# A graph-attention pass with 214 steps and 400 rounds of counts in place of 216 and 405

### What is the reference?

```python
# layer 0, for each edge: message of its source under its relation, score, softmax over the destination
msg_t = sum over r of einsum('ei,hio->eho', where(etype == r, h_t[src], 0), rel_weight[r])
msg_h = exp_map_zero(msg_t)
diff_t = log_map_zero(mobius_add(h_hyper[src], -h_hyper[dst]))
score = leaky_relu(einsum('ed,ehd->eh', diff_t, attn_vec[etype]))
alpha = exp(score - segment_max(score, dst)[dst]); alpha = alpha / segment_sum(alpha, dst)[dst]
w = alpha * 2.0 / (1.0 - C * sum(msg_h * msg_h) + EPS)
mid = segment_sum(w * msg_h, dst) / (segment_sum(w, dst) + EPS)
x = layernorm(x + exp_map_zero(mean over heads of log_map_zero(project_to_ball(mid))))
# layers 1 to 3: scaled segment sums of x[src] over dst, and the other way round
```

### What does the change do?

The number of steps becomes 214 and that of rounds 400. They were derived from the 432 items and the 1620 items of counts; those arrays, their layout on 108 partitions and the 27 blocks stay. The columns and rounds left out hold no edges. The last block has six steps and ten rounds, so the loops and two waits are cut to these ends.

```diff
-STEPS = COLS // S
+STEPS = 214
-ROUNDS = CITEMS // STEP
+ROUNDS = 400
-PER = ROUNDS // BLOCKS
+PER = CITEMS // STEP // BLOCKS
...
 def rounds_of(t):
-    return range(t * PER // BS, (t + 1) * PER // BS) if 0 <= t < STEPS else range(0)
+    return range(t * PER // BS, min((t + 1) * PER // BS, ROUNDS)) if 0 <= t < STEPS else range(0)
...
-                for k in range(PER // FLUSH):
+                for k in range(min(PER // FLUSH, FLUSHES - b * (PER // FLUSH))):
...
-                dve.wait_ge(products, 2 * BS * (b + 1))
-                dve.wait_ge(qd_ready, BS * (b + 1))
+                dve.wait_ge(products, 2 * min(BS * (b + 1), STEPS))
+                dve.wait_ge(qd_ready, min(BS * (b + 1), STEPS))
```

More of the change, by code:

```diff
@@ L57 @@
 TURNS = 8
-assert ITEMS >= -(-E // PAIR) + NT - 1 and ITEMS - (NT - 1) < PAIR_ROWS + 1
-assert CITEMS >= -(-E // P) + WINS - 1 and EP - E >= P
-assert COLS % BLOCK == 0 and ROUNDS % BLOCKS == 0 and ROUNDS % FLUSH == 0 and PER % FLUSH == 0
+assert STEPS * S >= 2 * (-(-E // PAIR) + NT - 1) and STEPS <= BLOCKS * BS and STEPS % 2 == 0
+assert ROUNDS * STEP >= -(-E // P) + WINS - 1 and ROUNDS <= BLOCKS * PER and EP - E >= P
+assert ITEMS - (NT - 1) < PAIR_ROWS + 1 and COLS % BLOCK == 0 and ROUNDS % FLUSH == 0 and PER % FLUSH == 0
 NODE = D + 1 + R * H
```

### What did one profiled run look like?

How to read it: one execution, slowest core, us unless ns; L and a number is a source line. 1 busy time by engine, 2 the same in 40 slices (tenths; PEclk the granted TensorE clock), 3 DMA queues, 4 the chain that set the end, 5 groups by cost and what they waited for, 6 DMA issues and landing times. The chain is left out here.

```text
span 1807.2 us, 33910 instructions
## 1 busy us (share of the span) xinstructions
PE 1328.3 (73%) x9910; PEld 1076.4 (60%) x9917; DVE 1486.8 (82%) x3361; ACT 858.2 (47%) x1704; POOL 1027.6 (57%) x1124
## 2 busy tenths in 40 slices
PE   2354526787887787887877777777777777688987
PEld 1122215666666666666666666666666664278977
DVE  6467755799999999999899999999999978845555
ACT  3765643454445545544455554445555443213540
POOL 1164347777777777777777777777777730000000
PEclk9687865699989999999899999999999978989989
DMA  4265566655566566565656566666666642900000
GB/s 106 13 238 209 240 264 172 176 172 172 173 176 173 176 174 177 172 175 169 175 165 176 173 177 174 176 177 173 181 180 175 176 97 96 371 1 2 2 2 19
DMA packets 95725, 279.91 MB, mean 155 GB/s; under 512 B 33626, under 2 KB 37695, under 8 KB 90870
## 3 DMA queue, kind: packets, MB, share of 16 engines
q0 software_dynamic: 56640, 165.84, 34.3%
q1 hardware_dynamic: 34786, 110.86, 16.2%
q10 hardware_dynamic: 4128, 1.05, 0.4%
HBM read 192.96 MB, written 84.71 MB: 154 GB/s over the span
## 5 line engine op out<-in xcount | busy, mean ns | idle before, releaser
L863 POOL DMA_INDIRECT att_ring<-message_table,l_msg_col x864 | 931.8, 1078 | 277.5 <-issue 260.3
L896 PE MATMUL att_part<-att_val,att_oh 128*128 128x265 f32 x1728 | 500.4, 438 | 184.6 <-ACT att_oh L1008 145.6
L896 PEld LDWEIGHTS att_part<-att_val,att_oh 128*128 128x128 f32 x1728 | 345.8, 210 | 278.8 <-ACT att_oh L1008 197.9
L961 ACT CAST att_windows<-att_cnt 128x500 f32 x405 | 232.5, 574 | 581.7 <-PE att_cnt L916 571.0
L886 PE MATMUL att_xd<-l_node,att_ohT 128*128 x1728 | 249.0, 289 | 32.3 <-issue 26.5
L1083 DVE TENSOR_TENSOR att_val<-att_ring,att_ex 128x1056 f32<-128x1056 f32 x216 | 269.7, 1249 | 0.9
L886 PEld LDWEIGHTS att_xd<-l_node,att_ohT 128*128 128x128 f32 x1728 | 221.7, 201 | 40.3 <-issue 40.1
L916 PE MATMUL att_cnt<-att_cell_h,att_lane_h 128*128 128x100 bf16 x1620 | 221.3, 268 | 0.0
L1072 DVE TENSOR_TENSOR g_sums<-g_sums,att_part 128x265 f32 x432 | 183.2, 424 | 39.9 <-PE att_part L896 26.8
L916 PEld LDWEIGHTS att_cnt<-att_cell_h,att_lane_h 128*128 128x128 bf16 x1620 | 145.5, 116 | 34.6 <-issue 9.4
L1008 ACT CAST att_oh<-att_oh 128x512 f32<-128x512 bf16 x216 | 142.8, 662 | 11.1 <-PE att_part L896 11.1
(11 more groups left out here) (354 smaller groups left out, 1808.2 us busy)
## 6 DMA issues: line engine op xcount, KB each, us to landing
matrix<-att_windows SPq DMA_DIRECT2D x81, 525.0 KB
message_table<-tab_row SPq DMA_DIRECT2D x25, 1476.0 KB, 6.1
tail_matrix<-matrix SPq DMA_DIRECT2D x8, 1950.0 KB, 17.2
att_ring<-message_table,l_msg_col POOLq DMA_INDIRECT x864, 3.5
tail_matrix<-matrix SPq DMA_DIRECT2D x2, 1975.0 KB, 27.6
att_brk<-breaks SPq DMA_DIRECT2D x27, 64.5 KB
rows<-prep_f SPq DMA_DIRECT2D x2, 816.0 KB
prep_w<-in_L_gnn_rel_weight ACTq DMA_DIRECT2D x2, 512.0 KB, 6.9
```

The costliest lines, as they stand in the source:

```text
L863: pool.indirect_dma_start(out=ring[:, t % RING, j, :], out_offset=None, in_=g.msg_dram[:, :], in_offset=bass.IndirectOffsetOnAxis(ap=g.msg ...
L896: m = pe.matmul(part[j][:, 0:OUTC], oh32[:, p % 2, 2 * j + h, :], val[:, p % 2, 2 * j + h, :], start=(h == 0), stop=(h == 1))
L961: act.copy(windows[:, bass.ds(at, BANKW)], cnt[r % 2][:, 0:BANKW]).then_inc(evacuated, 1)
```

### How long did it take before?

| what | value |
|---|---|
| median of 3 runs | 1805.66 us (1799.1 to 1808.07) |
| the profiled execution | 1809.14 us, span 1807.2 us |
| PE busy | 1328.3 us (73%) |
| DVE busy | 1486.8 us (82%) |
| ACT busy | 858.2 us (47%) |
| POOL busy | 1027.6 us (57%) |
| granted TensorE clock, mean | 0.896 |

### What did the forecast say?

The prediction took VectorE and GpSimd to bound the attention pass at once. Two steps of 5.6 us give 11.2 us, taken as 12 us with a share of slower last steps, for 1794 us, range 1786 to 1801.

### What happened to the run time?

Run time went down by 0.68%.

The changed kernel took 1790.22 us (median of 7 runs, 1784.58 to 1794.68), and the kernel before 1799.1 us (7 runs, 1795.06 to 1808.07). The ratio estimated from these runs is 0.9932 with a 95% interval of 0.9911 to 0.9954: 0.0068 x 1799.1 = 12.2 us less (8.3 to 16.0). The two medians alone differ by 8.9 us, a ratio of 0.9951, which lies inside the interval too; so the gain is known as 8 to 16 us and no closer. The profiled execution of after took 1791.35 us with a span of 1789.5 us and a mean granted clock of 0.901.

What follows compares the result with a forecast made beforehand.

Steps and rivals of the forecast that it cites:

- the emptying at the end: End of the attention pass: two turns are cut, one turn takes 2.15 us; weighing and adding move up by two turns.
- slower last steps: End of the attention pass: last steps before the change took 7.74 us from product to product, with TensorE's clock at 0.50 behind.
- the number of turns of the pass: Attention pass: two whole steps go and nothing is added, 2 x 5.6 = 11.2 us.
- the sum: Attention pass: two full steps at 5.6 us each, 11.2 us, taken as 12 us.
- The step on what bounds the pass: Attention pass: VectorE, busy 481 of 500 us, and GpSimd, gathering nearly without a gap, both bind; neither has slack.
- the two quotients behind the 5.6 us: Steady part of the pass: 1000 us over gathers' steps and over weighings, given as 5.58 and 5.62 us a step.
- The 0.8 us that the forecast added: End of the attention pass: the share for slower last steps, taking 11.2 us to 12 us.
- the upper case: End of the attention pass: if the two steps that go are of the slow 7.74 us kind, 15.5 us go.

### Why was the prediction right, and where it was not?

The prediction said: two whole steps leave a pass whose loops all run at 5.6 us a step, nothing is added, and the emptying at the end stays; so 11.2 us go, 12 us with a share of slower last steps, for 1794 us within 1786 to 1801.

- **The cause of the gain is the number of turns of the pass, and that step was right.** Measured were 1790.22 us and a ratio of 0.9932 (0.9911 to 0.9954), 12.2 us less; by the two medians it is 8.9 us. The distance between products is 5.605 us before and 5.572 us after, and from VectorE's last product to its first instruction behind the pass it is 46.8 and 47.4 us. With two more steps and five more rounds taken out, the kernel took 1779.69 us, a ratio of 0.9862 (0.9821 to 0.9903): 6.2 us for each of the four steps, against 6.1 us for each of the change's two. Both intervals hold the 5.6 us that the sum took.
- **The closeness of the number is partly luck.** The 1794 us were counted off 1805.66 us, the median of three runs before; seven runs have 1799.1 us. And a gain that is known only as 8 to 16 us doesn't tell 11.2 from 12 us.
- **The counts are a small part; the sum gave them no term of their own.** With the rounds alone cut to 400 and all 216 steps kept, the ratio was 0.9994 (0.9973 to 1.0016), so at most 4.9 us less.
- **The step on what bounds the pass was wrong.** It named VectorE, busy 481 of 500 us, and GpSimd, which issues its gathers nearly without a gap, as two limits at once. With gathers left out in one step of eight the changed kernel took 1790.39 us, as with all of them. With those gathers left out and VectorE's one-hot tiles of the counts too, VectorE's busy time fell from 5.3 to 4.4 us a step, and a step still took 5.51 us where it took 5.57. So neither engine, nor both together, sets the pace by more than about 1%. What is left is the exchange between TensorE and ScalarE: in that run VectorE waited 78.7 us in 1000 for TensorE's sums and 76.7 us for ScalarE's copy of the one-hots. In a step of that run in which ScalarE loads a function table ahead of the copy, TensorE took 6.05 us from sums to sums, and its sums started 0.05 us behind the end of the copy: there the exchange is seen to be the limit. A short step took 5.12 us, with 1.11 us of idle time before the sums that the copy explains only in small part. For these other steps the exchange is found by ruling out the other two engines and by the waits; no run made TensorE or ScalarE lighter.
- **The sum held although its reason was wrong,** because it was taken from the distance between steps and not from the busy time of the engines that it named. Had VectorE's work alone been the price, leaving its one-hot tiles of the counts out of almost every step would have given far more than the some 8 us that it gave beyond the change (1782.26 us, one execution). Five rounds of them, 3.2 us by their durations, are too little for the runs to tell. (One of the two quotients behind the 5.6 us is off in its last digit: 1000 / 179 is 5.59 and not 5.58, which changes nothing.)
- **The slower last steps were no property of the steps.** The 7.74 us between the last two products and the granted clock of 0.50 behind them stand in the one trace of before. With the same 216 steps and only fewer rounds, the last two distances were 4.85 and 3.75 us and the clock in the stretches behind them 0.78 and 0.88. The 0.8 us that the forecast added for it was harmless; the 15.5 us that it named as the upper case had no ground.
- **The gathers that went were not on the path at the end.** With the eight put back behind the others the ratio was 0.9946 (0.9921 to 0.9971), and GpSimd is done with them 38 us before the pass ends. A cost of a few us isn't ruled out.

The Trainium skill, in "Perfetto Trace Analysis", section "Identifying the Most-Contended Engine", says to take the engine with the highest occupancy as the bottleneck and to optimize it first. Here that is VectorE, at 95%, and the measurement differs: with its busy time down from 5.3 to 4.4 us a step, a step went from 5.57 to 5.52 us. The same section of the Trainium skill says that TensorE's matmul busy share is not a good measure of how close it is to roofline. No run here measures that; between 400 and 1400 us the share was 79% in every one of these kernels.

### What carries over to other kernels?

When loops of several engines are tied turn by turn, price a turn by its measured period, count how many turns go, and check that the filling and emptying at the ends stay as they are. A busy share of 95% doesn't show that an engine sets the period: ask what the others do in the same turn, and expect little from making one engine lighter when the exchange between others takes as long for the same turn (here 5.5 us on average). One odd stretch at the end of one trace is no basis for a term of the sum; look whether it returns in another trace.

### What was not expected of the hardware?

- The mean granted clock goes with the time of the kernel before: of 26 timings, the 12 at 0.897 or less had a median of 1808.7 us, and the 10 at 0.901 or more one of 1799.2 us. That fits a pass that hangs on TensorE, but the stages behind the pass use TensorE too, and in which part the time went is not shown.
- In one step TensorE's sums start 0.94 us behind the end of ScalarE's copy to which the profile puts their wait down (1014.95 and 1015.89 us), and in the next 0.05 us behind it (1021.89 and 1021.94 us). So a named releaser can have ended long before, and only the times of the two rows tell.
- A gather's time on GpSimd spreads from 947 to 2028 ns around a median of 956 ns, for transfers of one size. GpSimd therefore looks evenly full at 5.5 us a step (4 x 1.07 us and the gaps between), though the pass doesn't hang on it.
